# Second attention: row fetch before the split, projection in slot 1, band with four heads innermost

### Which function is being tuned?

```python
idx = jnp.arange(s)
dist = jnp.clip(idx[None, :] - idx[:, None], -R, R) + R      # R = 64
pe_k, pe_v = rel_emb_k[dist], rel_emb_v[dist]
q, k, v = ...                                                # from x @ W_qkv + b_qkv
q = q / sqrt(hd)
score = einsum('bhqd,bhkd->bhqk', q, k) + einsum('bhqd,qkd->bhqk', q, pe_k)
attn = softmax(score, axis=-1)
ctx = einsum('bhqk,bhkd->bhqd', attn, v) + einsum('bhqk,qkd->bhqd', attn, pe_v)
x = x + ctx @ W_out + b_out + moe_rows                       # the experts' rows are gathered and weighted
```

### Which lines change?

The indirect fetch of the rows of an odd tile stands ahead of the split in GpSimd's program. The projection of queries and keys and ScalarE's keeping of them are in slot 1 of the odd tile instead of slot 6, and the parts are sent one band earlier. The band's buffers in SBUF and in DRAM hold the four heads of a quarter innermost instead of two heads, so that a quarter is one run of 3072 bytes for each query instead of two of 1536; the strides of what ScalarE writes and VectorE reads follow.

```diff
-        Rt = m.sb("a1Rt", [P, HP, BAND, 2])
-        Sb = m.sb("a1Sb", [P, HP, 2 * REL + BAND, 2])
+        Rt = m.sb("a1Rt", [P, QUARTERS, BAND, HQ])
+        Sb = m.sb("a1Sb", [P, QUARTERS, 2 * REL + BAND, HQ])
...
             c0 = REL * (1 - it)
-            return Sb[:, hp, c0:c0 + T, n]
+            return Sb[:, hp // PQ, c0:c0 + T, hp % PQ * 2 + n]
...
                 def project_qk(n):
 
                     pe.wait_ge(sm["v_ready"], up(n - 1))
-                    pe.wait_ge(sm["X_ready"], up((n - 2) * 8 + 4))
+                    pe.wait_ge(sm["X_ready"], up((n - 2) * 8))
...
                         pe.wait_ge(sm["v_ready"], b + 1)
-                        pe.wait_ge(sm["qk_ready"], b + (2 if it == 0 else 3))
+                        pe.wait_ge(sm["qk_ready"], b + 3)
...
+                        if it == 1 and hp == 1:
+                            project_qk(r * 2 + par + 2)
                         if behind >= 2 and hp == 1:
                             project_out(s - 2)
...
-                        if it == 1 and hp == 6:
-                            project_qk(r * 2 + par + 2)
...
-                    nc.scalar.activation(Rt[:, hp, :, :], ps_R[:, :, :].rearrange("p n c -> p c n"), ACT.Copy).then_inc(sm["R_ready"], 1)
+                    nc.scalar.activation(Rt[:, hp // PQ, :, hp % PQ * 2:hp % PQ * 2 + 2], ps_R[:, :, :].rearrange("p n c -> p c n"), ACT.Copy).then_inc(sm["R_ready"], 1)
...
-                        if it == 1 and hp == 6:
+                        if it == 1 and hp == 1:
                             keep_qk(nc, act, front, ps_p, bias_q, bias_k, r * 2 + par + 2)
...
                         copy_x(r * 2 + par + 1)
-                        split_qk(nc.gpsimd, pool, front, one, r * 2 + par + 2, stacked[1 - par], (r + 1 + par) * STACK)
                     if tiles_behind(r, i) >= 2:
                         gather(r * 4 + i - 2)
+                    if it == 1:
+
+                        split_qk(nc.gpsimd, pool, front, one, r * 2 + par + 2, stacked[1 - par], (r + 1 + par) * STACK)
...
-                    ps = slice(q * PQ, (q + 1) * PQ)
                     sp.wait_ge(sm["R_ready"], s * HP + (q + 1) * PQ)
-                    c0 = 0 if it == 0 else 2 * (P - 1)
-                    sp.dma_start(skew[it][:, ps, c0:c0 + 2 * BAND], Rt[:, ps, :, :].rearrange("p n c h -> p n (c h)")).then_inc(skew_out[q], 16)
+                    c0 = 0 if it == 0 else HQ * (P - 1)
+                    sp.dma_start(skew[it][:, q, c0:c0 + HQ * BAND], Rt[:, q, :, :].rearrange("p c h -> p (c h)")).then_inc(skew_out[q], 16)
...
-                    sp.dma_start(Sb[:, ps, REL:REL + BAND, :].rearrange("p n c h -> p n (c h)"),
-                                 bass.AP(flat.tensor, flat.offset + 2 * (q * PQ * PITCH + P - 1),
-                                         [[2 * (HP * PITCH - 1), P], [2 * PITCH, PQ], [1, 2 * BAND]])).then_inc(skew_in[q], 16)
+                    sp.dma_start(Sb[:, q, REL:REL + BAND, :].rearrange("p c h -> p (c h)"),
+                                 bass.AP(flat.tensor, flat.offset + HQ * (q * PITCH + P - 1),
+                                         [[HQ * (QUARTERS * PITCH - 1), P], [1, HQ * BAND]])).then_inc(skew_in[q], 16)
...
+                    if it == 1:
+                        send_parts(sp, front, parts, r * 2 + par + 2)
                     send_band(s + 1, nit, 3)
                     fetch_band(s + 1, nit, 2)
-                    if it == 1:
-                        send_parts(sp, front, parts, r * 2 + par + 2)
```

More of the change, by code:

```diff
@@ L610 @@
 ZW = 16
-ZP = SLOTS // P * ZW // (2 * (P - 1))
-CLEARS = D // ZW + 2 * 8 // ZP
+CLEARS = D // ZW + 2 * 4
 def clear_dram(sp, zeros, slots_dram, skew, zeroed):
@@ L619, in clear_dram @@
                      zeros[:, :, :]).then_inc(zeroed, 16)
[L620 to L624, removed]
+    some = zeros[:, :, :].rearrange("p a b -> p (a b)")[:, 0:HQ * (P - 1)].unsqueeze(1)
+    for q in range(QUARTERS):
+        sp.dma_start(skew[0][:, q:q + 1, HQ * BAND:HQ * PITCH], some).then_inc(zeroed, 16)
+        sp.dma_start(skew[1][:, q:q + 1, 0:HQ * (P - 1)], some).then_inc(zeroed, 16)
 def gate1_stage(nc, logits, iota_e, ltri, ones_bf, gates, slot_ids, send_ids, group_base):
@@ L866 @@
 PQ = HP // QUARTERS
+HQ = H1 // QUARTERS
 HD = D // H1
@@ L1670 @@
     aps["eo"] = nc.dram_tensor("eo", (SLOTS, D), F32, kind="Internal").ap()
-    aps["skew"] = [nc.dram_tensor(f"skew{i}", (P, HP, 2 * PITCH), F32, kind="Internal").ap() for i in range(2)]
+    aps["skew"] = [nc.dram_tensor(f"skew{i}", (P, QUARTERS, HQ * PITCH), F32, kind="Internal").ap() for i in range(2)]
     aps["parts"] = nc.dram_tensor("parts", (P, PARTS, 3, T), BF16, kind="Internal").ap()
```

### What did one profiled run look like?

The page is one execution under the profiler, slowest core; times in us unless marked ns, Lnnn a source line. Parts: engine busy times, 40 slices in busy tenths (PEclk is TensorE's granted clock), DMA queues, the critical chain, the costliest instruction groups (busy, mean ns, idle before and its releaser), DMA issues. The chain is left out here.

```text
span 2303.3 us, 41554 instructions
## 1 busy us (share of the span) xinstructions
PE 1830.1 (79%) x13308; PEld 1367.1 (59%) x13308; DVE 886.8 (39%) x2802; ACT 769.8 (33%) x2089; POOL 441.4 (19%) x621
## 2 busy tenths in 40 slices
PE   3789999999999999405999986676767677767675
PEld 3567777777787777303555544455555555555553
DVE  3323333333333333540222214344444444445442
ACT  1331222222222222101222226454545454545552
POOL 1001111111111111175000001222222222222222
PEclk9998999999999999556999997877888787878887
DMA  2009200000000000042233216655556555656553
GB/s 54 29 0 68 44 0 0 0 0 0 0 0 0 0 0 0 1 112 85 86 95 93 83 47 189 173 159 160 168 166 166 154 170 156 165 155 177 163 166 103
DMA packets 249060, 195.00 MB, mean 85 GB/s; under 512 B 81395, under 2 KB 237902, under 8 KB 248901
## 3 DMA queue, kind: packets, MB, share of 16 engines
q1 hardware_dynamic: 240070, 179.07, 29.4%
q0 software_dynamic: 5376, 12.44, 1.9%
q10 hardware_dynamic: 3456, 1.57, 0.3%
HBM read 113.56 MB, written 79.31 MB: 84 GB/s over the span
## 5 line engine op out<-in xcount | busy, mean ns | idle before, releaser
L1336 ACT ACTIVATE a1Pm<-a1Pm,a1nmx 128x256 f32<-128x256 f32 x512 | 254.3, 501 | 191.6 <-DVE a1nmx L1398 191.6
L1398 DVE CUSTOM_DVE_ANT_0 a1Pm<-a1ps_S,a1Sb 128x256 f32<-128x256 f32 x512 | 195.8, 420 | 229.1 <-issue 226.8
L587 DVE TENSOR_TENSOR a0MT<-a0ps_M,mask 128x384 f32<-128x384 f32 x256 | 142.8, 558 | 313.2 <-PE a0ps_M L500 313.2
L551 ACT ACTIVATE a0qk<-a0ps_qk 128x512 f32<-128x512 f32 x128 | 76.4, 597 | 431.0 <-PE a0ps_qk L476 431.0
L1331 ACT ACTIVATE a1Rt<-a1ps_R 128x384 f32<-128x384 f32 x264 | 128.6, 487 | 228.9 <-PE a1ps_R L1205 216.0
L846 DVE TENSOR_TENSOR f1hid<-f1ge,f1ps_b 128x512 f32<-128x512 f32 x96 | 65.9, 686 | 286.0 <-PE f1ps_b L788 267.3
L1273 PE MATMUL a1ps_c<-a1w_out,a1cT 128*128 128x128 f32 x64 | 18.9, 387 | 193.7 <-DVE a1cT L1413 193.7
L1224 PE MATMUL a1ps_T<-ident,a1Pm 128*128 128x128 f32 x1024 | 172.4, 295 | 0.2 <-ACT a1Pm L1336 0.2
L584 DVE TENSOR_TENSOR a0AT<-a0ps_A,mask 128x384 f32<-128x384 f32 x256 | 130.9, 553 | 65.7 <-PE a0ps_A L485 65.7
L498 PE MATMUL a0ps_M<-a0AT 128*128 128x256 f32 x512 | 153.0, 381 | 0.0
L476 PE MATMUL a0ps_qk<-xnT_all,a0w_qk 128*128 (+1 forms) x512 | 145.1, 406 | 2.5 <-POOL a0w_qk L453 2.5
(11 more groups left out here) (248 smaller groups left out, 3464.0 us busy)
## 6 DMA issues: line engine op xcount, KB each, us to landing
skew<-a1Rt SPq DMA_DIRECT2D x132, 384.0 KB, 3.6
a1Sb<-skew SPq DMA_DIRECT2D x131, 384.0 KB, 3.9
a1stk<-parts SPq DMA_DIRECT2D x102, 192.0 KB
f1w<-in_L_ffn_w_kernel SPq DMA_DIRECT2D x32, 344.0 KB
parts<-a1prt SPq DMA_DIRECT2D x18, 576.0 KB
a1stk<-parts SPq DMA_DIRECT2D x153, 64.0 KB
f1wo<-in_L_ffn_wo_kernel SPq DMA_DIRECT2D x16, 320.0 KB
slots<-zeros SPq DMA_DIRECT2D x8, 512.0 KB, 15.1
```

The source lines that it names most:

```text
L587: nc.vector.tensor_tensor(MT[h][:, :], ps_M[h][:, 0:HB], mask[:, :], ALU.mult).then_inc(M_ready, 1)
L1336: nc.scalar.activation(Pm[:, place(h), :], Pm[:, place(h), :], ACT.Exp, bias=nmx[it][:, h:h + 1], scale=-1.0, accum_out=den[it][:, h:h + 1 ...
L1398: nc.vector.tensor_tensor_reduce(out=Pm[:, place(h), :], in0=ps_S[hp % 2][:, n, :], in1=bias_of(it, hp, n), scale=-1.0, scalar=3.0e38, op0 ...
```

### How long did it take before?

| | |
|---|---|
| time, median of 3 runs | 2298.81 us (2288.73 to 2300.95) |
| profiled execution | 2304.91 us, span 2303.3 us |
| TensorE busy | 1830.1 us (79%) |
| VectorE busy | 886.8 us (39%) |
| ScalarE busy | 769.8 us (33%) |
| GpSimd busy | 441.4 us (19%) |
| score addition, L1398 | 512 times, mean 420 ns |
| band copy, L1331 | 264 times, mean 487 ns |
| DMA packets | 249060, 195.00 MB, 237902 of them under 2 KB |
| band to DRAM, band from DRAM | 132 and 131 issues of 384 KB, 3.6 and 3.9 us to landing |
| TensorE clock granted, mean | 0.88 |

### Faster or slower?

Run time went down by 8.9%.

The changed kernel takes 2094.67 us, median of 8 runs (2090.29 to 2098.53), against 2301.92 us before in the same comparison: ratio 0.9109, 95% interval 0.909 to 0.9128, 207 us less.

The account below looks back on a forecast made before the run. The prediction took VectorE's wait for the fetched rows, with TensorE nearly idle, as the loss: 2298.8 - 192.3 = 2106.5 us, then - 25 for the clock and + 13 for slower reading and the split gave 2094 us, range 2055 to 2145.

Parts of the forecast that it names:

- the wait that makes up nearly the whole of the sum: End of odd tiles, second attention: VectorE's 15 waits for fetched rows, 192.3 us, go whole, leaving 2106.5 us.
- the two smaller terms: Second attention: 25 us less from TensorE's clock, 13 us more for VectorE's band reading and GpSimd's split beside it.
- The clock: Even tiles: without the hole TensorE's clock should not fall, up to 54 us less; half or less expected back.
- the step that missed: Second attention: VectorE reading the band at 16 byte steps and GpSimd's split beside it cost 10 to 15 us.
- The rival: Score addition doubles from 0.42 us, all on the path: 215 us more, 2321 us; chance 2 in 100 in full.
- The step of 16 bytes: VectorE's band reading: one hit per 16-byte SBUF line where two are wanted; no row of the trace showed that step.

### Why was the prediction right?

The prediction, 2094 us, and the direction held: the wait that makes up nearly the whole of the sum was read rightly. That the sum met the measured 2094.7 us within a microsecond is luck, as the two smaller terms are each a few us off and one has the wrong cause. TensorE's waits from 1380 us on (total us, times, longest) show what went and what came. Before:

```profile
PE a1ps_c L1273 <- DVE a1cT L1413: 193.7, 16, 13.3
PE a1ps_S L1214 <- issue: 18.0, 6, 3.1
...
PE a1ps_R L1205 <- DMA a1stk<-parts: 12.0, 2, 7.8
```

After:

```profile
PE a1ps_R L1205 <- DMA a1stk<-parts: 27.2, 10, 7.1
PE a1ps_S L1214 <- issue: 25.2, 6, 4.3
...
PE a1ps_c L1273 <- DVE a1cT L1413: 3.3, 3, 2.5
```

Between the two profiled executions (spans 2303.3 and 2097.7 us, 205.6 us apart) TensorE's idle time fell by 175.3 us and its busy time by 30.3. Point by point:

- **Main cause.** The kernel lost some 12.8 us at the end of an odd tile, 15 times, 192.3 us in all, in which VectorE waited for the experts' rows and TensorE behind it (L1273 waits for the product `a1cT`, which VectorE makes after adding the rows). GpSimd fetched those rows only after a split of 8.0 us, and the split waited for a projection in slot 6. The prediction let this wait go whole, and that was right: VectorE's wait for the rows isn't in the trace after, TensorE's wait behind it fell by 190.4 us, and the time fell by 207 us, from 2301.9 to 2094.7.
- **What removed it.** The prediction named both moves, the fetch ahead of the split and the projection in slot 1, and did not say which carries the gain. With the projection moved alone (and its parts sent one band earlier) the kernel took 2105.3 us, as the split then ends early enough for the rows (16.8 us of the wait left); with both moves and the old layout it took 2095.8 us. So the fetch order is worth the last 10 us. With the fetch moved alone it took 2249.7 us: the rows came in time, but the parts left GpSimd after the odd tile, the stacks and the bands behind them in SyncE's order came late, and TensorE's idle time ahead of the relative band grew from 39.4 to 137.8 us. Besides, VectorE's work at the end of the tile fell beside the split and took 49 us longer, so that 20.4 us of TensorE's wait for it stayed, and TensorE's busy time grew by 26.5 us. The wait for the rows had hidden these costs, all of the same root, the late projection.
- **The clock.** The prediction saw up to 54 us in it if the clock no longer fell, and counted half, as ScalarE, VectorE and the DMA queues would then be close. The size is about right: TensorE's busy time fell by 30.3 us (1830.1 to 1799.8), and for the same 775 matmuls of a loop turn from 81.8 to 77.1 us, at a granted clock of 0.92 instead of 0.80. The reason is another: the clock still falls. These are an even tile, an odd tile and the even tile that starts the next turn of the hardware loop (length, busy us of TensorE's matmuls, its loads, VectorE, ScalarE and GpSimd, granted clock, DMA share, GB/s):

```profile
1689.00:1708.80 19.80, 18.69 (x185) 13.67 (x183) 14.80 (x52) 14.09 (x44) 2.35 (x5) 0.91 0.94 231
1708.80:1729.00 20.20, 17.77 (x192) 13.66 (x191) 17.01 (x63) 15.37 (x48) 10.43 (x10) 1.00 0.67 218
1729.00:1753.20 24.20, 21.42 (x193) 17.06 (x194) 15.15 (x53) 14.45 (x45) 2.35 (x4) 0.79 0.79 201
```

At the turn of the loop TensorE stands idle for 4.07 us, up to 1731.78, and the tile has a clock of 0.79, no better than the 0.81 of an even tile behind the old hole. The other even tile has 0.91.

- **What was given back, the step that missed.** The prediction took back 10 to 15 us for VectorE's reading at 16 byte steps and for the split beside the tile's work. The amount is about what is missing: of the 190.4 us of TensorE's wait that went, 175.3 arrived as less idle time. The cause is another. The reading did slow, by 47% (420 to 618 ns, 101 us of VectorE's time in all), but with the reading put back to 8 byte steps in the changed kernel the time stayed, 2094.0 us. What came instead is 15.2 us more of TensorE's wait for the stacked parts (12.0 to 27.2) and 7.2 us more in six waits, one in each turn of the hardware loop, that nothing in the profile ends (18.0 to 25.2), while other small waits shrank by as much as the latter. With a third of each stack hardly moved, all but 10.2 us of the wait for the stacks went, and the time fell to 2083.9 us. That the stacks are late because the DMA queues move the same bytes in a turn of 85 us instead of 113, with their share at 0.76 instead of 0.57, fits this and is not shown by itself.
- **The rival.** A doubled score addition wholly on the path would have made 2321 us. The addition grew by half of that, 198 ns instead of 420, and it is not free by nature: with the layout changed alone, in the old order, the kernel took 2333.0 us against 2299.9, 33 us slower, with TensorE's waits for VectorE 20.9 us longer. In the new order nothing of it is seen in the time. TensorE waits for the stacks 48.1 us with the old layout, 39.8 us with the new one read at 8 byte steps, and 27.2 us with the new one, at 2095.8, 2094.0 and 2094.7 us. A reading that fits, and that no run shows, is that slower additions eat into a wait that would be there anyway; how much of the difference is theirs and how much the longer transfers' was not separated.
- **The step of 16 bytes.** The Trainium skill, SBUF — State Buffer, section Door 1: The DMA port swizzle, wants two hits in each 16-byte line of SBUF. The traces agree: one float per line cost 618 ns, two floats per line 420 ns, in the same buffer with the same transfers. What it costs the kernel was decided by what else was waiting.

### What carries over to other kernels?

When an engine waits for a transfer that a slow helper issues late, look for what makes the helper late: moving the first producer (here the projection, five slots earlier) removed the wait and most of the next one behind it, moving only the transfer exposed the next one. A layout that slows an engine can cost nothing in one order and 33 us in another; measure it in the order in which it will run, and read the wait that absorbs it. After a hole is closed, count the DMA share again, since the same bytes then have less time.

### What did the runs show of the hardware?

The score addition reads 256 floats from PSUM and 256 from SBUF: 420 ns at a step of 8 bytes, 615 ns at 16 (medians). ScalarE's band copy, which now writes two floats and skips two, went from 487 to 518 ns for 384 elements.

In the run with only the fetch moved, VectorE's `combine`, whose tensors are both in SBUF, fell beside GpSimd's split and took 1.54 us instead of the median 0.352:

```profile
1746.50 1.47 POOL L928 TENSOR_TENSOR a1prt<-a1qkf,one 128x768 bf16<-128x768 f32 x1 [25.77 <-ACT a1qkf L917]
1746.57 1.54 DVE L1428 SCALAR_TENSOR_TENSOR x_all<-a1rows,gates,x_all 128x128 f32 x1
...
1748.04 1.64 POOL L934 TENSOR_TENSOR a1low<-a1qkf,a1prt 128x768 f32<-128x768 f32 x1
...
1748.26 1.56 DVE L1428 SCALAR_TENSOR_TENSOR x_all<-a1rows,gates,x_all 128x128 f32 x1 [0.15 <-DVE x_all L1428]
```

Each addition ends 0.14 us behind the GpSimd instruction that it met: 1748.11 behind 1747.97, and 1749.82 behind 1749.68. The Trainium skill, SBUF — State Buffer, section Who interferes with whom, says that a VectorE instruction with two inputs in SBUF contends with a GpSimd one that reads SBUF, and that the one that comes first holds the ports for its whole length; these two pairs agree. The score addition, with one input in PSUM, was not touched: its longest was 426 ns in the run that read at 8 byte steps, with the split beside it in every odd tile. In the new order `combine` and the split no longer meet. The longest `combine`, 508 ns, is of a kind that met GpSimd's copy `a1xb` (L1491): with that copy at 1708.80 for 0.40 us, the addition from 1708.84 took 0.49 us and ended 0.13 us behind it.

A VectorE copy with a single input, `a1rrep` (L1436, out of `a1rden`, both in SBUF), met the split too in the run with only the fetch moved: from 1751.63 it took 1.40 us instead of the median 0.227, beside a GpSimd instruction from 1751.30 for 1.64 us, and ended 0.09 us behind it. The two kinds of VectorE instruction together account for 48.5 of the 49.0 us that VectorE's busy time grew by in that run.
